# Cluster scores from one 512 wide product per block, two pairs scored together, buffers on multiples of 64 bytes

## What was changed

- The two moving operands dx_hi and dx_lo become one buffer `dx`, in which the high part and the rest of a tile lie side by side. `add_dots` issues one product of 512 columns where two of 256 stood, and the two halves of its result stay apart in PSUM.
- VectorE adds the halves (`add_halves`) when a pair is complete; the ScalarE copy of dots is gone. The next pair's first product waits for this addition.
- turn, copy, mix, hits and merge work on four batches (a quad) in place of two, at the positions of every second pair.
- `any_hit` holds four batches and moves to the shared region; `cluster_id` has 16 words (64 bytes) on each partition in place of 1.

```diff
 DT_AT = {at + 1: pair for pair, at in enumerate(SCORED)}
-TURN_AT = {at + 6: pair for pair, at in enumerate(SCORED)}
-XC_AT = {at + 8: pair for pair, at in enumerate(SCORED)}
-MIX_DOTS_AT = {at + 12: pair for pair, at in enumerate(SCORED)}
-HITS_AT = {at + 14: pair for pair, at in enumerate(SCORED)}
-MERGE_AT = {at + 17: pair for pair, at in enumerate(SCORED)}
+QUADS = UNITS // 2
+QUAD = SCORED[1::2]
+TURN_AT = {at + 6: quad for quad, at in enumerate(QUAD)}
+XC_AT = {at + 8: quad for quad, at in enumerate(QUAD)}
+MIX_DOTS_AT = {at + 12: quad for quad, at in enumerate(QUAD)}
+HITS_AT = {at + 14: quad for quad, at in enumerate(QUAD)}
+MERGE_AT = {at + 17: quad for quad, at in enumerate(QUAD)}
 AGG_AT = {SCORED[b // 2] + (1 if b % 2 == 0 else 5): b for b in range(EARLY)}
...
         sel_bc = sb("sel_bc", [P, P], BF16)
-        any_hit = sb("any_hit", [P, 2, NC], F32)
...
         onehot = sb("onehot", [P, HALF], BF16)
-        cluster_id = sb("cluster_id", [P, 1], F32)
+        cluster_id = sb("cluster_id", [P, 16], F32)
         row_part = sb("row_part", [P, ROWS], F32)
...
             return early.enter_context(nc.sbuf_tensor(name, shape, dt))
-        dx_hi = sb_early("dx_hi", [P, 2, HALF], F32R)
-        dx_lo = sb_early("dx_lo", [P, 2, HALF], F32R)
+        dx = sb_early("dx", [P, 2, CHUNK, 2, 2 * P], F32R)
         c_w = sb_early("c_w", [P, KT, 2, NC], F32R)
...
         att_diag = sb_early("att_diag", [B, B * K], F32)
-        dots = sb_early("dots", [P, 2 * P], F32)
-        xc = sb_early("xc", [P, 2, NC], F32)
+        dots = sb_early("dots", [P, 2, 2 * P], F32)
+        xc = sb_early("xc", [P, 4, NC], F32)
         stacked = sb_early("stacked", [P, NC], F32)
...
         c_rowsum = sb_early("c_rowsum", [P, NC], F32)
-        scores = sb_early("scores", [P, 2, NC], F32)
...
+        scores = sb_early("scores", [P, 4, NC], F32)
+        any_hit = sb_early("any_hit", [P, 4, NC], F32)
...
         e_ps = ctx.enter_context(nc.psum_tensor("e_ps", [P, 2, BANK], F32))
-        dots_ps = e_ps[:, 0, 0:2 * P]
-        xc_ps = e_ps[:, 1, 0:2 * NC].rearrange("p (b c) -> p b c", b=2)
-        sc_ps = e_ps[:, 1, P:2 * P].rearrange("p (b c) -> p b c", b=2)
+        dots_ps = e_ps[:, 0, :]
+        xc_ps = e_ps[:, 1, 0:4 * NC].rearrange("p (b c) -> p b c", b=4)
+        sc_ps = e_ps[:, 1, 4 * NC:8 * NC].rearrange("p (b c) -> p b c", b=4)
         csum_ps = e_ps[:, 1, 3 * P:3 * P + NC]
...
                         sp.wait_ge(agg_ready, B)
-                        sp.wait_ge(hits_merged, PAIRS)
+                        sp.wait_ge(any_ready, 2)
                         sp.wait_ge(row_turned_ready, 1)
...
                 if f < AGG_RING:
-                    sp.wait_ge(scores_made, PAIRS)
+                    sp.wait_ge(scores_made, QUADS)
                 else:
...
                 of = x_raw[:, index % X_RING:index % X_RING + 2, (c % 2) * BANK:(c % 2 + 1) * BANK]
-                to = dx_hi[:, c % 2, :].rearrange("p (k b t) -> p b k t", k=CHUNK, b=2)
+                to = dx[:, c % 2, :, 0, :].rearrange("p k (b t) -> p b k t", b=2)
                 nc.scalar.copy(to, of.rearrange("p b (k t) -> p b k t", k=CHUNK)).then_inc(dx_hi_ready, 1)
-            def copy_dots(pair):
-                act.wait_ge(dx_used, 4 * pair + 4)
-                if pair >= 1:
-                    act.wait_ge(xc_made, pair)
-                nc.scalar.copy(dots[:, :], dots_ps).then_inc(dots_ready, 1)
-            def copy_xc(pair):
-                act.wait_ge(xc_made, pair + 1)
-                if pair >= 1:
-                    act.wait_ge(scores_made, pair)
+            def copy_xc(quad):
+                act.wait_ge(xc_made, quad + 1)
+                if quad >= 1:
+                    act.wait_ge(scores_made, quad)
                 nc.scalar.copy(xc[:, :, :], xc_ps).then_inc(xc_ready, 1)
-            def exp_scores(pair):
-                act.wait_ge(neg_max_ready, pair + 1)
-                for i in range(2):
+            def exp_scores(quad):
+                act.wait_ge(neg_max_ready, quad + 1)
+                for i in range(4):
                     nc.scalar.activation(scores[:, i, :], scores[:, i, :], ACT.Exp, bias=neg_max[:, i:i + 1],
...
                     split_dots_x(DX_AT[at])
-                if at in DT_AT:
-                    copy_dots(DT_AT[at])
                 if at in XC_AT:
...
                 of = x_raw[:, index % X_RING:index % X_RING + 2, (c % 2) * BANK:(c % 2 + 1) * BANK]
-                hi = dx_hi[:, c % 2, :].bitcast(F32).rearrange("p (k b t) -> p b k t", k=CHUNK, b=2)
-                to = dx_lo[:, c % 2, :].rearrange("p (k b t) -> p b k t", k=CHUNK, b=2)
+                hi = dx[:, c % 2, :, 0, :].bitcast(F32).rearrange("p k (b t) -> p b k t", b=2)
+                to = dx[:, c % 2, :, 1, :].rearrange("p k (b t) -> p b k t", b=2)
                 dve.wait_ge(dx_hi_ready, i + 1)
...
                                         ALU.subtract).then_inc(dx_lo_ready, 1)
-            def find_hits(pair):
-                b = 2 * pair
-                dve.wait_ge(scores_made, pair + 1)
+            def add_halves(pair):
+                dve.wait_ge(dx_used, 4 * pair + 4)
+                if pair >= 2:
+                    dve.wait_ge(xc_made, pair // 2)
+                nc.vector.tensor_reduce(dots[:, pair % 2, :], dots_ps.rearrange("p (a n) -> p n a", a=2), AX_X,
+                                        ALU.add).then_inc(dots_ready, 1)
+            def find_hits(quad):
+                b = 4 * quad
+                dve.wait_ge(scores_made, quad + 1)
                 dve.wait_ge(c_rowsum_ready, 1)
-                if pair >= 1:
-                    dve.wait_ge(hits_merged, pair)
-                for i in range(2):
+                if quad >= 1:
+                    dve.wait_ge(hits_merged, quad)
+                for i in range(4):
                     nc.vector.scalar_tensor_tensor(out=scores[:, i, :], in0=c_rowsum[:, :], scalar=agg_b[:, b + i:b + i + 1],
...
                                                    op1=ALU.add).then_inc(scores_ready, 1)
-                dve.wait_ge(scores_ready, 2 * pair + 2)
+                dve.wait_ge(scores_ready, 4 * quad + 4)
                 nc.vector.tensor_reduce(row_max[:, :], scores[:, :, :], AX_X, ALU.max).then_inc(row_max_ready, 1)
-                dve.wait_ge(row_max_ready, pair + 1)
+                dve.wait_ge(row_max_ready, quad + 1)
                 nc.vector.tensor_scalar(neg_max[:, :], row_max[:, :], -INV_TEMPERATURE, None,
                                         ALU.mult).then_inc(neg_max_ready, 1)
-            def merge_hits(pair):
-                b = 2 * pair
-                dve.wait_ge(probs_ready, 2 * pair + 2)
+            def merge_hits(quad):
+                b = 4 * quad
+                dve.wait_ge(probs_ready, 4 * quad + 4)
                 nc.vector.reciprocal(exp_inv[:, :], exp_sum[:, :]).then_inc(exp_inv_ready, 1)
-                dve.wait_ge(exp_inv_ready, pair + 1)
-                for i in range(2):
+                dve.wait_ge(exp_inv_ready, quad + 1)
+                for i in range(4):
                     nc.vector.tensor_scalar(scores[:, i, :], scores[:, i, :], exp_inv[:, i:i + 1], THRESHOLD,
                                             ALU.mult, ALU.is_gt).then_inc(hit_ready, 1)
-                dve.wait_ge(hit_ready, 2 * pair + 2)
-                nc.vector.tensor_reduce(query_sel[:, b:b + 2], scores[:, :, :], AX_X, ALU.max)
-                if pair == 0:
+                dve.wait_ge(hit_ready, 4 * quad + 4)
+                nc.vector.tensor_reduce(query_sel[:, b:b + 4], scores[:, :, :], AX_X, ALU.max)
+                if quad == 0:
                     dve.wait_ge(any_zeroed, 1)
...
                 if b >= AGG_RING:
-                    dve.wait_ge(scores_made, (b - AGG_RING) // 2 + 1)
+                    dve.wait_ge(scores_made, b // 4)
                 nc.vector.tensor_reduce(agg_w[:, slot, :], terms, AX_X, ALU.add).then_inc(agg_w_ready, 1)
...
                     nc.vector.tensor_copy(c_rowsum[:, :], csum_ps).then_inc(c_rowsum_ready, 1)
+                if at in DT_AT:
+                    add_halves(DT_AT[at])
                 if at in DX_AT:
...
                 if at == ANY_AT:
-                    dve.wait_ge(hits_merged, PAIRS)
+                    dve.wait_ge(hits_merged, QUADS)
                     for i in range(2):
-                        nc.vector.tensor_tensor(any_both[:, i, :], any_hit[:, 0, :], any_hit[:, 1, :],
+                        nc.vector.tensor_reduce(any_both[:, i, :], any_hit[:, :, :].rearrange("p b n -> p n b"), AX_X,
                                                 ALU.max).then_inc(any_ready, 1)
...
                     stat = c_w[:, CHUNK * c + k, :, :].rearrange("p a c -> p (a c)")
-                    for j, moving in enumerate((dx_hi, dx_lo)):
-                        last = nc.tensor.matmul(dots_ps, stat, moving[:, c % 2, k * 2 * P:(k + 1) * 2 * P],
```

(58 more changed lines are left out.)

## What the kernel has to compute

```python
y   = einsum('boi,bih->boh', agg_w, x) + agg_b[:, :, None]   # 32 x 128 x 2048, as 4096 rows
dots  = softmax(y @ centroids.T / 0.1, axis=-1)              # 4096 x 64
hits  = dots > 0.01
query_sel   = any(hits, axis=1)
cluster_sel = any(hits, axis=0)
row_sel     = cluster_sel[assignments]
dense = y @ weight.T + bias                                  # weight 2048 x 2048
out   = x + where(query_sel[:, None] & row_sel[None, :], dense, 0)
```

## Where the time went without the edit

| | value |
|---|---|
| time, median of 3 runs | 1411.93 us |
| time of the profiled execution | 1411.09 us |
| span of the profiled execution | 1409.3 us |
| TensorE (PE) busy | 1395.6 us, 99% |
| VectorE (DVE) busy | 1077.4 us, 76% |
| ScalarE (ACT) busy | 395.2 us, 28% |
| weight loads (PEld, overlapped) | 1160.8 us, 82% |
| HBM traffic over the span | 262 GB/s |
| products of the z work, L1324 | 84% of the chain that ended last |
| products on agg, L1275 | 6% of that chain |
| dots, L1238 | 4% of that chain |

### Profiler output for the unedited kernel

How to read it: one execution, slowest core, us unless ns; L and a number is a source line. 1 busy time by engine, 2 the same in 40 slices (tenths; PEclk the granted TensorE clock), 3 DMA queues, 4 the chain that set the end, 5 groups by cost and what they waited for, 6 DMA issues and landing times.

```text
span 1409.3 us, 16772 instructions
## 1 busy us (share of the span) xinstructions
PE 1395.6 (99%) x6447; PEld 1160.8 (82%) x6447; DVE 1077.4 (76%) x1105; ACT 395.2 (28%) x502; POOL 86.6 (6%) x171
## 2 busy tenths in 40 slices
PE   7999999999999999999999999999999999999998
PEld 6888888888888788888888888888888888888887
DVE  6787769567764978989978987455678898897777
ACT  5446534464333211222112131011211122211111
POOL 0000000000000000000100001100000000000000
PEclk9999999999999999999999999999999999999999
DMA  8449544766538788987889988899977786777641
GB/s 295 155 152 340 198 187 151 257 234 213 171 130 280 264 294 323 352 324 272 319 292 340 364 322 310 283 345 386 364 279 251 285 305 239 281 258 278 213 144 77
DMA packets 113023, 370.91 MB, mean 263 GB/s; under 512 B 12576, under 2 KB 25264, under 8 KB 112944
## 3 DMA queue, kind: packets, MB, share of 16 engines
q1 hardware_dynamic: 90048, 286.47, 57.2%
q0 software_dynamic: 22896, 83.37, 15.3%
HBM read 281.70 MB, written 88.09 MB: 262 GB/s over the span
## 4 chain that ended last, share of the span: by engine, by line
PE 95%; DVE 3%; DMA 1%; issue 1%; ACT 0%; SPq 0%; DVEq 0%
PE z_ps L1324 84%; PE e_ps L1275 6%; PE e_ps L1238 4%; DMA w_raw<-in_w 1%; PE e_ps L1262 0%; PE e_ps L1254 0%; DVE z_lo L954 0%; DVE c_buf L943 0%; DVE temp L981 0%; DVE w_lo L933 0%; DVE temp L973 0%; DVE c_buf L945 0%; DVE x_raw L902 0%; DVE temp L967 0%; DVE w_raw_late L928 0%
## 5 line engine op out<-in xcount | busy, mean ns | idle before, releaser
L1324 PE MATMUL z_ps<-w_hi,x_hi 128*128 128x512 f32 (+1 forms) x1800 | 560.3, 391 | 8.8 <-ACT w_hi L779 8.8
L1324 PE MATMUL z_ps<-w_lo,x_hi 128*128 128x512 f32 (+1 forms) x1800 | 556.6, 389 | 0.0
L1324 PE MATMUL z_ps<-w_hi,x_lo 128*128 128x512 f32 (+1 forms) x1800 | 555.7, 389 | 0.0
L1324 PEld LDWEIGHTS z_ps<-w_lo,x_hi 128*128 128x128 f32 x1800 | 338.4, 188 | 71.8 <-DVE w_lo L933 0.7
L1324 PEld LDWEIGHTS z_ps<-w_hi,x_lo 128*128 128x128 f32 x1800 | 338.3, 188 | 71.2
L1324 PEld LDWEIGHTS z_ps<-w_hi,x_hi 128*128 128x128 f32 x1800 | 331.9, 188 | 73.9 <-issue 10.1
L765 ACT CAST x_hi<-x_raw 128x1024 fp32r<-128x1024 f32 x80 | 84.2, 1053 | 618.0 <-PE z_ps L1324 592.1
L945 DVE TENSOR_TENSOR c_buf<-c_buf,z_ps 128x1024 f32<-128x1024 f32 x95 | 114.5, 1218 | 85.5 <-PE z_ps L1324 84.4
L973 DVE TENSOR_TENSOR temp<-temp,e_ps 128x1024 f32<-128x1024 f32 x63 | 76.8, 1219 | 76.8 <-PE e_ps L1275 76.5
L921 DVE TENSOR_TENSOR x_lo<-x_raw,x_hi 128x1024 fp32r<-128x1024 f32 x80 | 97.5, 1219 | 9.3 <-ACT x_hi L765 9.3
L1042 DVE TENSOR_TENSOR dx_lo<-x_raw,dx_hi 128x1024 fp32r<-128x1024 f32 x64 | 78.0, 1221 | 34.6 <-ACT dx_hi L818 34.6
(11 more groups left out here) (115 smaller groups left out, 922.1 us busy)
## 6 DMA issues: line engine op xcount, KB each, us to landing
x_raw<-in_xT SPq DMA_DIRECT2D x188, 512.0 KB, 6.7
w_raw<-in_w SPq DMA_DIRECT2D x78, 512.0 KB, 6.3
c_buf<-partial_m SPq DMA_DIRECT2D x64, 512.0 KB, 5.5
fin<-in_x SPq DMA_DIRECT2D x64, 512.0 KB, 5.8
out<-fin POOLq DMA_DIRECT2D x63, 512.0 KB, 5.3
partial_m<-c_buf POOLq DMA_DIRECT2D x32, 512.0 KB, 3.0
w_raw<-in_w_rows SPq DMA_DIRECT2D x32, 512.0 KB, 6.3
partial_n<-c_buf POOLq DMA_DIRECT2D x32, 512.0 KB, 5.8
```

Of the source, the lines that this page charges most:

```text
L1324: last = nc.tensor.matmul(piece_z(c) if n == LAST else z_of(n)[:, c, :], xt[:, s, kt * P:(kt + 1) * P], wt[:, j % W_RING, cols], start=(kt ...
```

## Forecast, written ahead of the run

The prediction took TensorE to bound the kernel where the change acts. Dots 3.2, turn and mix 1.4 and buffer alignment 1.4 made 6.0 us off 1411.9, so 1405.9 us, range 1402.8 to 1409.8.

## Timing with the edit

Faster: a run takes 0.58% less time than it did.

The kernel after takes 1403.88 us (median of 6 runs, 1402.49 to 1404.49) against 1411.82 us (6 runs, 1410.97 to 1412.47): a ratio of 0.9942, 95% interval 0.9932 to 0.9951, or 7.9 us less. The profiled span went from 1409.3 to 1402.1 us.

The account below looks back on a forecast made before the run.

Parts of the forecast that it names:

- only what TensorE issues counts: Where the change acts, TensorE is busy all the time, so only its instructions matter while other engines keep delivering; no size.
- The start of the buffers: Agg products: z_hi and z_lo behind cluster_id cost 0.04 us at each of 63 visits; 2.5 us, weighted to 1.4.
- The dots: Dots visits: four products of 512 columns replace eight of 256, 0.96 to 0.91 us, 3.2 us over 64 visits.
- The quads: Turn and mix: visits fall from 32 to 16, each saving 0.09 us in the z products behind, about 1.4 us.
- No new wait of TensorE: VectorE's 16 additions replace ScalarE's copies of dots; with VectorE idle a quarter of its time, TensorE should not wait.
- The strongest case for slower: VectorE's queued additions reach TensorE late, stalling 1 us at each of 15 pairs, about 1422 us; chance of slower 0.06.

## Review

### Why the prediction was right in its time, and where its terms were off

The prediction said 1405.9 us, from 1402.8 to 1409.8, most likely faster; measured were 1403.88 us, 7.9 us less. It argued that only what TensorE issues counts. That held: TensorE's busy time fell by 7.6 us, at a granted clock of 1.00 before and 0.999 after, while VectorE's grew from 1077.4 to 1082.0 us at the cost of one wait of 0.5 us.

A visit, in what follows, is the group of products that TensorE issues for the dots, for a turn or a mix, or on agg, before it goes back to the z products. Before the change, the operands of the dots and the moving operands z_hi and z_lo of the agg products started 32 bytes past a multiple of 64, because the one word of `cluster_id` lies in front of them; after it they start on a multiple of 128.

**The main cause.** The gain comes from TensorE products of 512 columns whose moving operand starts on a multiple of 128 bytes, and from dots that are one product of 512 columns in place of two of 256; the second pays fully only with the first. With only the buffers moved the kernel took 1407.64 us (3.8 us less than before); with only the wide dots 1410.09 us (1.4 us less, not resolved from zero); with both and nothing else 1404.25 us (7.6 us less); with the full change but the buffers left where they were 1409.45 us. A multiple of 64 is not enough, though the title says so: with z_hi and z_lo 64 bytes past a multiple of 128, and nothing else changed, the kernel took 1413.21 us, as slow as before.

**The start of the buffers, forecast at 2.5 us with a little over one half, so 1.4 us: the cause was right, the term too small.** From one visit of agg products to the next took 12.30 us before and 12.24 after; added up over all 63 visits, with the z products behind them, it is 4.1 us. The forecast counted the six products alone (1.40 to 1.36 us) and left out that the five z products behind a slow visit are slow as well (48 of them in 10.90 us, then 10.88). With 32 bytes put in front of z_hi and behind z_lo, which moves only these two to a better start, the kernel took 1407.87 us, 3.6 us less: within the noise the whole of this term. And the dots have a share that the forecast did not give to the start at all, which follows.

**The dots, forecast at 3.2 us from 0.96 to 0.91 us: the size of the visit came out, the reason did not.** The forecast gave all of it to the width. From one dots visit to the next, 24 z products included:

| dots | buffers 32 past a multiple of 64 | buffers on a multiple of 128 |
|---|---|---|
| products of 256 columns | 6.41 us | 6.42 us |
| products of 512 columns | 6.38 us | 6.34 us |

Added up over all 64 visits of each trace, with the z products in front and behind, the width alone gives 1.9 us, the start alone costs 0.4 us, and both together give 3.8 us. So a narrow product is held by something that a better start doesn't cure. What that is, the trace doesn't show: within a visit its products start every 119 to 120 ns either way (8 in 0.95 and 0.96 us). Nor is it shown which operand's start counts for the wide dots, since the centroids c_w, held in TensorE while dx moves through it, start as dx does in every variant. The z product just ahead of a dots visit takes 235 ns from start to start where they lie 32 past a multiple of 64 and 227 ns where they lie on a multiple of 128; ahead of an agg visit, whose held operand agg never moved, it is 227 ns in both kernels. So a part of the gain may belong to c_w.

The z products run at 5.44 us for 24, 227 ns each. The Trainium skill, "TensorE: Matmul & The Clock Gate", section "Wait — 56ns, not 53.3ns?", gives 215.7 ns from start to start for back-to-back products of 512 columns once the array is warm. Here each product also has its own weight load, and no row reaches that figure; the 227 ns of this trace are what an estimate has to go by.

**The quads, forecast at 16 x 0.09 = 1.4 us: mis-sized.** The delay of 0.10 us in the twelve z products behind a turn (2.82 against 2.72 us) is indeed paid once and not twice. But a visit of eight small instructions takes 0.84 us where two of four took 2 x 0.39 = 0.78, which takes 0.06 of the 0.10 back. What is left, 0.04 x 16 = 0.6 us, agrees with the two kernels that differ only in the quads, 1404.25 and 1403.88 us, a difference that the runs don't resolve.

**No new wait of TensorE: nearly right.** VectorE's addition of the halves takes 0.69 us. Once, near 71 us, it held TensorE up, for 0.5 us, where VectorE had first to finish x_lo. The strongest case for slower, a stall at each of 15 pairs that would end at about 1422 us, did not come. The timeline of the kernel after, from 69 to 73 us (start, length, what, idle before):

```profile
69.11 1.23 DVE L916 TENSOR_TENSOR x_lo<-c_buf,x_hi 128x1024 fp32r<-128x1024 f32 x1 [1.12 <-ACT x_hi L768]
...
70.26 0.69 DVE L1045 TENSOR_REDUCE dots<-e_ps 128x256 f32<-128x512 f32 x1
...
71.09 1.17 PE L1242 MATMUL e_ps<-dx,c_w 128*128 128x512 f32 x4 [0.49 <-DVE dots L1045]
```

**The sum.** Agg 4.1, dots 3.8 and quads 0.6 make 8.5 us, from start to start over all products of the two traces; TensorE's busy time fell by 7.6. After its first product it was interrupted 7 times in place of 3, and each time the product ahead counts 389 ns and not the 227 to the next start, 0.6 us in all; 0.3 us are left over. The profiled span fell by 7.2 us: TensorE stood idle 1.8 us longer after its first product (3.3 in place of 1.6 us; 0.5 us more by the wait for the halves, 0.6 by waits for z_lo in front of agg products, 0.5 by two waits within 14 us of the start), but in the profiled execution its first product came 1.4 us earlier (7.4 in place of 8.8 us, when w_hi was ready). That is chance: in the kernel with z_hi and z_lo 64 past a multiple of 128, which is otherwise the kernel before, it also came at 7.4 us.

The total was off by only 2 us, and that is in part luck: agg and dots gave 7.9 us where the forecast had 4.6, and the quads and the waits took some of it back. What carried the forecast is that it looked for the gain in TensorE's own products and gave the start of the buffers a chance before any run had shown it.

### What to carry to other kernels

Where TensorE is the bound, compare the start to start time of the same shape of product between lines of the chain: six products in 1.40 us beside others at 1.36 can be a sign of where the moving operand lies, and a buffer of one word in front of it is enough to cause it. Print the start addresses and put moving operands on a multiple of 128 bytes; here that was worth 3.8 us for one changed line. Read a visit together with what runs behind it, since a part of its cost shows there, and test two changes both apart and together before one of them gets the credit.

### What the runs showed of the hardware that was not expected

- The start of a moving operand in SBUF mattered to TensorE for the agg products, float32-sized and 512 columns wide: six took 1.40 us at 32 past a multiple of 64, 1.39 at 64 past a multiple of 128, and 1.36 on a multiple of 128; the 48 products behind them took 10.90, 10.93 and 10.88 us. Whether the start counts by itself, or against that of the other operands, which lie on multiples of 128 in all of these kernels, was not tried. Nor was the start of the operand that TensorE holds moved alone.
- The Trainium skill, "SBUF — State Buffer", section "Operand start alignment", lets a 4-byte operand start at any multiple of 4 bytes, as a rule of what is legal. These kernels agree with that, as they run with buffers 32 bytes past a multiple of 64; the time is another matter: moving z_hi and z_lo by 32 bytes took 3.6 us off 1411.46 us.
- VectorE and ScalarE showed no such difference here: the subtraction that writes z_lo took 1221 ns both at 32 past a multiple of 64 and on a multiple of 128, the cast that writes z_hi 1052 and 1053 ns.
- With products of 256 columns the better start gave nothing: 6.41 and then 6.42 us from visit to visit. The turns, of 64 columns, took 0.39 us whether their moving operand lay on a multiple of 64 or 32 bytes past one.
